# The shared expert of one expert stage computed in the route phase before it, with the route phase written out and five row buffers

### What does this kernel compute?

```python
def _L1_ffn_ref(hidden_states, gate_W, w1_e, w3_e, w2_e, w1_s, w3_s, w2_s):
    B, S, D, F, E, NS, K = (2, 128, 128, 512, 8, 8, 2)
    ...
    probs = softmax(flat @ gate_W.T)
    top_v, top_i = jax.lax.top_k(probs, K)          # two of eight experts
    ...
    g = silu(einsum('td,edf->etf', flat, w1_e))
    u = einsum('td,edf->etf', flat, w3_e)
    out_e = einsum('etf,efd->etd', g * u, w2_e)
    routed = einsum('te,etd->td', gates, out_e)
    gs = silu(einsum('bsd,ndf->nbsf', hidden_states, w1_s))
    us = einsum('bsd,ndf->nbsf', hidden_states, w3_s)
    shared = einsum('nbsf,nfd->bsd', gs * us, w2_s) / NS   # every token
    return 0.5 * shared + 0.5 * routed
...
x = x + 0.5 * _L1_ffn_ref(_layernorm(x), ...)       # route phase, expert stage
x = x + _L1_attn_ref(_layernorm(x), ...)            # attention stage
x = x + 0.5 * _L1_ffn_ref(_layernorm(x), ...)       # expert stage, final phase
```

### What was edited?

The route phase is written out for all sequences, without a loop, with row buffers five deep and a scatter semaphore for each buffer. It takes the rows of a sequence that it has transposed for the logits through the shared expert's up projections (256 tokens at a time), Silu, the product and the down projections, and adds the result to x. The first layer-1 expert stage has no shared blocks, and the attention stage behind it fetches two terms instead of three. The shared expert's weights are loaded in the load phase. The second layer-1 expert stage keeps its shared blocks. The core of the diff:

```diff
-W1_PIECE = (EXPERTS + 1) * W1 // SEQS
+W1_PIECE = EXPERTS * W1 // SEQS
...
+ROWS_DEEP = 5
...
             sp.dma_start(c.w[:, 0:EXPERTS * W0], t["w0"]).then_inc(c.weights, 16)
+            sp.dma_start(c.w[:, EXPERTS * W1:], t["w1"][:, EXPERTS * W1:]).then_inc(c.shared_weights, 16)
...
 def route_phase(nc, c, t, n):
...
-        rt = Route(ph, c, 1)
-        hT_ps, logit_ps, count_ps = c.ps[:, 0, :], c.ps[:, 1, :], c.ps[:, 2, :]
+        rt = Route(ph, c, 1, ROWS_DEEP)
+        sg = ph.sb("s_sg", [P, CHUNKS, 2 * P])
+        hid = ph.sb("s_hid", [P, CHUNKS, 2 * P])
+        hT_ps, logit_ps, count_ps, y_ps = c.ps[:, 0, :], c.ps[:, 1, :], c.ps[:, 2, :], c.ps[:, 7, 0:2 * D]
+        up_ps = [c.ps[:, 3 + 2 * w:5 + 2 * w, :].rearrange("p a (f q) -> p (a f) q", f=2) for w in range(2)]
...
+        bodies = range(SEQS + 4)
...
         def _(sp):
-            def body(i, r):
-                f.fetch(nc, sp, i, r)
-                rt.scatter_shared(nc, sp, i - 2, (r - 2) % DEEP)
+            for i in bodies:
+                f.fetch(nc, sp, i, i % DEEP)
...
         def _(pool):
-            def body(i, r):
-                f.rsqrt(nc, pool, i - 1)
-                rt.name_rows(nc, pool, i - 1, (r - 1) % DEEP, DEEP)
-                rt.scatter(nc, pool, i - 3, (r - 3) % DEEP)
...
+            for i in bodies:
+                rt.scatter(nc, pool, i - 3, (i - 3) % ROWS_DEEP)
+                f.rsqrt(nc, pool, i)
+                rt.name_rows(nc, pool, i, i % ROWS_DEEP, ROWS_DEEP)
...
         def _(dve):
+            def normalise(b):
+                dve.wait_ge(f.rs_steps.sem, f.rs_steps.after(b))
+                if b >= ROWS_DEEP:
+                    dve.wait_ge(*rt.sent(b - ROWS_DEEP))
...
+            def middle(b):
+                dve.wait_ge(s_silu.sem, s_silu.after(b))
+                dve.wait_ge(s_up.sem, s_up.after(b))
+                if b >= 1:
+                    dve.wait_ge(s_down.sem, s_down.after(b - 1))
+                nc.vector.tensor_tensor(hid[:, :, :], sg[:, :, :], up_ps[1], ALU.mult).then_inc(s_hid.sem, 1)
+
+            def add_shared(b):
+                dve.wait_ge(s_down.sem, s_down.after(b))
+                x = c.X[:, 2 * b:2 * b + 2, :]
+                nc.vector.scalar_tensor_tensor(x, y_ps.rearrange("p (k d) -> p k d", k=2), 0.25 / EXPERTS, x, ALU.mult,
+                                               ALU.add).then_inc(s_added.sem, 1)
+
+            for i in bodies:
+                if live(i - 1):
+                    normalise(i - 1)
+                if live(i - 2):
+                    middle(i - 2)
+                f.combine(nc, dve, i, i % DEEP)
+                if live(i - 3):
+                    add_shared(i - 3)
                 for part in range(rt.choice_parts):
-                    rt.choices(nc, dve, i - 2, (r - 2) % DEEP, logit_ps, part)
-                    rt.take_slots(nc, dve, i - 3, r, count_ps, part)
...
+                    rt.choices(nc, dve, i - 1, (i - 1) % ROWS_DEEP, logit_ps, part)
+                    rt.take_slots(nc, dve, i - 2, (i - 2) % ROWS_DEEP, count_ps, part)
...
         def _(act):
...
+            for i in bodies:
+                rt.take_hT(nc, act, i - 1, hT_ps)
+                rt.double(nc, act, i - 1, (i - 1) % ROWS_DEEP)
+                if live(i - 1):
+                    act.wait_ge(s_up.sem, s_up.after(i - 1, 1))
+                    if i >= 2:
+                        act.wait_ge(s_hid.sem, s_hid.after(i - 2))
+                    nc.scalar.activation(sg[:, :, :], up_ps[0], ACT.Silu).then_inc(s_silu.sem, 1)
+                rt.gate_exp(nc, act, i - 1, (i - 1) % ROWS_DEEP)
...
         def _(pe):
...
+            at = EXPERTS * W1
+            pe.wait_ge(c.shared_weights, 16)
+            for i in bodies:
+                b = i - 1
+                if live(b):
+                    rt.transpose(nc, pe, b, b % ROWS_DEEP, hT_ps)
+                    rt.logits(nc, pe, b, logit_ps)
+                    if b >= 1:
+                        pe.wait_ge(s_hid.sem, s_hid.after(b - 1))
+                    for w in range(2):
+                        for m in range(CHUNKS):
+                            ins = nc.tensor.matmul(up_ps[w][:, m, :], c.w[:, at + w * FF + m * P:at + w * FF + (m + 1) * P],
+                                                   rt.hT[:, :], start=True, stop=True)
+                        ins.then_inc(s_up.sem, 1)
+                b = i - 2
+                if live(b):
+                    pe.wait_ge(s_hid.sem, s_hid.after(b))
+                    if b >= 1:
+                        pe.wait_ge(s_added.sem, s_added.after(b - 1))
+                    for k in range(2):
+                        for m in range(CHUNKS):
+                            ins = nc.tensor.matmul(y_ps[:, k * D:(k + 1) * D], hid[:, m, k * P:(k + 1) * P],
+                                                   c.w[:, at + 2 * FF + m * D:at + 2 * FF + (m + 1) * D], start=m == 0,
+                                                   stop=m == CHUNKS - 1)
+                    ins.then_inc(s_down.sem, 1)
+                b = i - 1
+                if live(b):
+                    rt.counts(nc, pe, b, b % ROWS_DEEP, count_ps)
...
-                  lambda n: moe_phase(nc, c, t, n, 1),
-                  lambda n: attention_phase(nc, c, t, n, [("band", 3, 1)]),
-                  lambda n: moe_phase(nc, c, t, n, 1),
+                  lambda n: moe_phase(nc, c, t, n, 1, 0),
+                  lambda n: attention_phase(nc, c, t, n, [("band", 2, 1)]),
+                  lambda n: moe_phase(nc, c, t, n, 1, TILES),
```

In the expert stage, the pads, the table and the first loads wait for one another in this order when there are no shared blocks:

```diff
-                if i + 5 == (6 if layer else 0):
+                if i + 5 == (6 if shared else 0):
                     pad()
```

More of the change, by code:

```diff
@@ L58 @@
 HALF = P // 2
-SHARED_BLOCKS = (0, TILES)
-BLOCKS = tuple(SHARED_BLOCKS[n] + (n + 1) * TILES + EXPERTS - 1 for n in range(2))
+ROUTED_BLOCKS = tuple((n + 1) * TILES + EXPERTS - 1 for n in range(2))
 BIG = 1.0e30
@@ L65 @@
 KEPT = 8
-LEAD = 7
+ROWS_DEEP = 5
 TURN = 8
@@ L180, in allocate @@
     c.weights = ctx.enter_context(nc.semaphore("weights"))
+    c.shared_weights = ctx.enter_context(nc.semaphore("shared_weights"))
     return c
@@ L256, in _ @@
                 ins.then_inc(split, 1)
[L259 to L267, removed]
 def live(b):
@@ L332, in __init__ @@
         self.c, self.terms, self.twice = c, terms, twice
-        if terms == 3:
-            self.y = c.A[:, 0:6 * DEEP, :].rearrange("p (r k t) d -> p r k t d", r=DEEP, k=3)
+        if terms > 1:
+            self.y = c.A[:, 0:2 * terms * DEEP, :].rearrange("p (r k t) d -> p r k t d", r=DEEP, k=terms)
         else:
@@ L345, in __init__ @@
         self.y_landed = ph.count("y_landed", 16 * terms)
-        self.stat_steps = ph.chain("stat_steps", {0: 2, 1: 3, 3: 5}[terms])
+        self.stat_steps = ph.chain("stat_steps", {0: 2, 1: 3, 2: 4, 3: 5}[terms])
         self.rs_steps = ph.chain("rs_steps", 8 if twice else 2)
@@ L375, in combine @@
             stand_apart(dve, ch, b)
-        if self.terms == 3:
+        if self.terms > 1:
             for k in range(2):
@@ L383, in combine @@
                 dve.wait_ge(ch.sem, ch.so_far(b))
-            ch.step(nc.vector.scalar_tensor_tensor(x, self.y[:, r, 2, :, :], 0.25 / EXPERTS, x, ALU.mult, ALU.add))
-            dve.wait_ge(ch.sem, ch.so_far(b))
-            stand_apart(dve, ch, b)
+            if self.terms == 3:
+                ch.step(nc.vector.scalar_tensor_tensor(x, self.y[:, r, 2, :, :], 0.25 / EXPERTS, x, ALU.mult, ALU.add))
+                dve.wait_ge(ch.sem, ch.so_far(b))
+                stand_apart(dve, ch, b)
         for t in range(2):
@@ L434, with __init__ @@
 class Route:
-    def __init__(self, ph, c, layer):
+    def __init__(self, ph, c, layer, deep=DEEP):
         self.c, self.layer, self.k = c, layer, layer + 1
         E = EXPERTS
-        self.rows = ph.sb("rows", [P, DEEP, 2, self.k, ROW])
+        self.rows = ph.sb("rows", [P, deep, 2, self.k, ROW])
         self.stats = ph.sb("r_stats", [P, 2, ph.nc.vector.BN_STATS_DIM])
@@ L446, in __init__ @@
         self.mx, self.mx2, self.tie = ph.sb("mx", [P, 2]), ph.sb("mx2", [P, 2]), ph.sb("tie", [P, 2])
-        self.best, self.next = ph.sb("best", [P, DEEP, 2, E], BF16), ph.sb("next", [P, DEEP, 2, E], BF16)
-        self.both = ph.sb("both", [P, DEEP, 2, E], BF16) if layer else self.best
-        self.ex, self.sum = ph.sb("ex", [P, DEEP, 2, E]), ph.sb("sum", [P, 2])
+        self.best, self.next = ph.sb("best", [P, deep, 2, E], BF16), ph.sb("next", [P, deep, 2, E], BF16)
+        self.both = ph.sb("both", [P, deep, 2, E], BF16) if layer else self.best
+        self.ex, self.sum = ph.sb("ex", [P, deep, 2, E]), ph.sb("sum", [P, 2])
         self.others = ph.sb("others", [P, 2, E])
@@ L454, in __init__ @@
         self.choice_parts, self.slot_parts = (7, 5) if layer else (3, 4)
-        self.idx = ph.sb("s_idx", [P, DEEP, 2, 2], I32)
+        self.idx = ph.sb("s_idx", [P, deep, 2, 2], I32)
         self.stat_steps = ph.chain("r_stat_steps", 2)
```

(64 more changed lines are left out.)

### Where does the old version spend its time?

One profiled execution on the slowest core, in us unless ns is written; L12 is line 12 of the kernel. 1 busy time (PEld: TensorE's weight loads), 2 busy tenths in 40 slices (PEclk: granted clock), 3 DMA queues, 4 the chain that ended last, 5 costly groups with the idle time before them and its releaser, 6 DMA issues. The chain is left out here.

```text
span 2396.2 us, 53971 instructions
## 1 busy us (share of the span) xinstructions
PE 1835.7 (77%) x19288; PEld 1375.5 (57%) x19288; DVE 1369.7 (57%) x4022; ACT 1035.2 (43%) x1914; POOL 871.6 (36%) x1185
## 2 busy tenths in 40 slices
PE   0688784939999887874932499995598887699992
PEld 0345444925555454443921499994254454699991
DVE  2799953226666789963256434442478886334445
ACT  0477662415555667752411124442154444234440
POOL 3354522422222345422446433332234443233330
PEclk9799987959999989987955699997699999799996
DMA  6434311234444333411234211111444441111115
GB/s 214 104 91 113 97 28 44 58 78 110 102 103 102 96 105 88 116 36 38 63 107 123 67 49 50 49 50 45 106 116 121 120 115 38 51 48 48 50 48 148
DMA packets 233168, 199.78 MB, mean 83 GB/s; under 512 B 27323, under 2 KB 208699, under 8 KB 232722
## 3 DMA queue, kind: packets, MB, share of 16 engines
q1 hardware_dynamic: 204626, 158.48, 26.2%
q0 software_dynamic: 15232, 31.62, 4.0%
q10 hardware_dynamic: 13056, 6.29, 0.9%
HBM read 107.52 MB, written 93.08 MB: 84 GB/s over the span
## 5 line engine op out<-in xcount | busy, mean ns | idle before, releaser
L889 ACT ACTIVATE prob<-ps 128x1024 f32<-128x1024 f32 (+2 forms) x512 | 454.4, 888 | 332.6 <-PE ps L1192 330.0
L1025 DVE TENSOR_REDUCE m<-ps 128x4 f32<-128x1024 f32 (+1 forms) x384 | 416.7, 1085 | 153.9 <-PE ps L1174 146.1
L1609 POOL DMA_INDIRECT outs<-y,x_in x284 | 271.6, 956 | 546.4 <-DVE y L1543 545.8
L1639 PE MATMUL ps<-xT,ws 128*128 128x128 f32 x2896 | 361.2, 276 | 0.0
L1639 PEld LDWEIGHTS ps<-xT,ws 128*128 128x128 f32 x2896 | 349.4, 193 | 2.4
L1530 DVE TENSOR_TENSOR hidT<-sg,ps 128x512 f32<-128x512 f32 x206 | 141.5, 687 | 335.2 <-ACT sg L1552 335.2
L1655 PE MATMUL ps<-w,hidT 128*128 (+1 forms) x2272 | 300.3, 275 | 1.2 <-DVE hidT L1530 1.2
L1655 PEld LDWEIGHTS ps<-w,hidT 128*128 128x128 f32 x2272 | 276.0, 192 | 1.7 <-issue 1.6
L1552 ACT ACTIVATE sg<-ps 128x512 f32<-128x512 f32 x206 | 123.0, 597 | 336.8 <-PE ps L1639 336.8
L1174 PE MATMUL ps<-k,q 48*128 48x256 bf16 (+2 forms) x2304 | 194.3, 258 | 90.3 <-DVE m L1025 68.9
L1210 PE MATMUL ps<-prob,v 128*32 128x256 f32 (+4 forms) x4608 | 255.1, 342 | 0.4
(11 more groups left out here) (294 smaller groups left out, 2843.3 us busy)
## 6 DMA issues: line engine op xcount, KB each, us to landing
parts<-part SPq DMA_DIRECT2D x128, 192.0 KB
q<-parts SPq DMA_DIRECT2D x128, 192.0 KB, 3.4
k<-parts SPq DMA_DIRECT2D x128, 192.0 KB, 4.4
x_in<-rows SPq DMA_DIRECT2D x284, 66.0 KB, 1.9
parts<-part SPq DMA_DIRECT2D x128, 128.0 KB
parts<-part SPq DMA_DIRECT2D x128, 64.0 KB
w<-in_w SPq DMA_DIRECT2D x16, 432.0 KB, 4.1
A<-outs SPq DMA_DIRECT2D x48, 128.0 KB, 2.7
```

The lines of the kernel that those rows point to most:

```text
L889: nc.scalar.activation(prob[:, unit % 4, :, 0:width], second_ps[:, :, 0:width], ACT.Exp, scale=SCALE).then_inc(exp_done.sem, 1)
L1025: ins = nc.vector.reduce_max(m[:, :, :, u], first_ps[:, :, 0:kind.first_width].rearrange("p h (t k) -> p t h k", t=2), AX)
L1609: nc.gpsimd.indirect_dma_start(out=c.outs[:, :], out_offset=bass.IndirectOffsetOnAxis(ap=x_in[:, i % TURN, D:D + 1].bitcast(I32), axis=0), ...
L1639: ins = nc.tensor.matmul(up[w][:, f * P:(f + 1) * P], weights[:, f * P:(f + 1) * P], xT[:, (i + 1) % 4, :], start=bool(layer), stop=bool(l ...
```

### How long did it take before?

| | |
|---|---|
| time, median of 3 runs | 2389.33 us (2386.4 to 2393.3) |
| the profiled execution's own time | 2397.99 us |
| its span in the trace | 2396.2 us |
| PE busy | 1835.7 us (77%) |
| DVE busy | 1369.7 us (57%) |
| ACT busy | 1035.2 us (43%) |
| POOL busy | 871.6 us (36%) |
| moved by DMA | 199.78 MB |

### Did it help?

Faster: a run takes 3.9% less time than it did.

The changed kernel takes 2298.12 us (median of 4 runs, 2290.04 to 2302.93) against 2391.32 us (4 runs, 2386.4 to 2394.73): a ratio of 0.9608, 95% interval 0.9571 to 0.9646, some 93 us less.

A forecast was written before the change was run, and what follows sets the result against it. TensorE was taken to bound the first layer-1 expert stage and to become the route phase's limit. The terms -90 + 11 + 36 - 2 = -45 us gave 2344 us, range 2314 to 2376 us, chance of faster 0.88.

The forecast's parts named there:

- The blocks are worth 90 us in the expert stage: First layer-1 expert stage: 32 shared blocks of 25 matmuls, 113 ns each, all on the path, leave it, about -90 us.
- its start costs 11 us without them: Start of the first layer-1 expert stage: pads and table, no longer hidden by shared blocks, come first, about +11 us.
- Five buffers take the wait for scatters away: Route phase: row buffers wait for scatters; five remove that wait, and GpSimd's four scatters with the rsqrt stay under 8 us.
- The route phase goes from 7.3 to 9.7 us a sequence and gives back 36 us: Route phase: the moved shared work adds 2.4 us a sequence over 15 intervals, +36 us.
- TensorE becomes the limit: Route phase: TensorE sets the pace, about 9 us a sequence at the high clock and 14.8 at the low.
- The projections: Route phase: sixteen double-width and sixteen single-width matmuls a sequence, 5.4 us at full clock or 11.3 at the low.
- Transpose, hT, logits and counts: Route phase: these stand in series with the projections, about 3.5 us a sequence.
- A part of the projections runs at the low clock: Route phase: most projections run at the high clock, so a sequence is taken at 9.7 us rather than 9.
- at worst all of them: Route phase: waits keep the clock low, 14.8 us a sequence, 112 us given back, 2420 us; chance of slower 0.07.
- The attention stage gains 2 us: Attention stage behind the first layer-1 expert stage: one fetch and addition fewer per sequence, about -2 us.

### Why the prediction had the side and not the size

It was predicted that the kernel would become 45 us faster; it became 93 us faster (2391.32 to 2298.12 us). The main cause of the measured outcome is that 32 blocks of shared expert left a stage in which TensorE was busy all the time (the stage went from 293.2 to 215.0 us), while the route phase that took the same arithmetic over had TensorE idle for three quarters of the time and became no longer: 109.4 us before, 105.5 us after, from the first to the last rows. Two runs show the first half by themselves: with the route phase rewritten and no shared arithmetic in it, the kernel took 2376.05 us with the shared blocks in the expert stage (and with them the store of their rows and the third term) and 2294.77 us without, 81 us less.

- **The blocks are worth 90 us in the expert stage, and its start costs 11 us without them: right.** The stage lost 78.3 us. From its first table step to its first up projection it went from 2.7 to 13.4 us, so the blocks themselves were worth 89 us.
- **Five buffers take the wait for scatters away: right.** With three buffers in the changed kernel a sequence took 8.05 us instead of 7.03, and the kernel 2310.18 us.
- **The route phase goes from 7.3 to 9.7 us a sequence and gives back 36 us: wrong, and this is the step that failed.** It went to 7.03 us, which is 40 us of the 48 us by which the forecast missed. That TensorE becomes the limit was right: it is busy 93% of the loop and waits only for ScalarE's copy of the transposed rows (hT), half a microsecond a sequence. The projections were priced well, too: 5.3 us from the first up instruction to the counts, where 5.4 were predicted. What was mis-sized is what stands in series with them. Transpose, hT, logits and counts were put at 3.5 us, for which no rows were given. The trace before has 2.5 us for them, at the clock of 0.50, besides the counts' wait for the ranking. In the new loop they take 1.6 us (6.92 - 5.34): the two transposes 0.42 us where the trace before had 0.69, the logits 0.61 where it had 1.02, and the ranking goes on while TensorE works on the projections. So the sum at the high clock should have been 7 us, not 9; over 15 intervals that is 28 of the 40 us, and about half of that could be read in the trace before.
- **A part of the projections runs at the low clock (9.7 us instead of 9.0), at worst all of them (14.8 us, 2420 us in all): wrong.** Only the first sequence did: its sixteen up instructions took 6.44 us, those of the second 3.72 us, and behind that the granted clock was 1.00. The allowance of 0.7 us a sequence is another 10 of the 40 us. The shared expert raises the clock by its own work: with the arithmetic left out it was 0.50 between 1232 and 1320 us, and the median of a transpose was 433 ns, where the changed kernel had 306. This also shortened the chain that every sequence passes.
- **What the arithmetic costs in its new place.** With it left out of the changed kernel, a sequence took 6.63 us, 0.40 us less, and GpSimd's scatters set the pace; whole runs show no difference (2294.77 us). With the route phase alone rewritten and the shared expert left where it was, a sequence also took 6.64 us and the kernel was 0.5% faster than before (2376.05 against 2388.29 us). So the rewriting gave about 10 us and the arithmetic took about 6 us of it back, for 89 us in the other stage. In the prediction the rewriting had no price of its own.
- **The attention stage gains 2 us: too small.** It gained 10 us. With a third fetch and addition put back, 7 us of it came back in the trace (whole runs 2306.47 us). Sixteen additions of 0.42 us are 6.7 us, which suggests that each is on the path of its sequence; no run tried the fetch without the addition, and the other 3 us of the 10 are not accounted for.

The stretch up to the route phase was 3.8 us shorter in the trace after; over six traces it varied between 1207.8 and 1220.9 us with the length of the traced execution, so it is not counted as gain. The arithmetic was not tried in a route phase with the old loop, so whether it needs the rewriting is open.

### What carries over to other kernels?

Here work that took 89 us in one stage added 6 us to a neighbouring one, rewritten for it, whose engine was waiting for others. So look for a neighbouring stage that has the operands on chip and that engine idle, rather than for a faster way to do the work where it is. When a stage gets such work, price the engine's own chain anew, at the clock that the new load brings and with the waits that the new work fills, instead of adding the work to the old chain; and take each term from rows, the small ones too: here the step that failed rested on a term without rows. Look also at what the moved result saves its reader: here a fetch and an addition per sequence were worth 7 us.

### What did the runs show of the hardware?

TensorE's clock in the route phase went with the load: granted 0.50, its lower level of 1.2 GHz, with the engine 28% busy (24.36 of 88 us, arithmetic left out), and 1.00, that is 2.4 GHz, with it 93% busy (85.38 of 92 us); with the arithmetic in, only the first sequence's up projections took the longer time (6.44 us, then 3.72). The Trainium skill, page "TensorE: Matmul & The Clock Gate", Part 1, says that a monitor of how busy the array is switches its clock between these two; the trace agrees, with 0.50 and 1.00 in the two kernels.

A Silu and an Exp in every sequence cost two table loads of 1.28 us on ScalarE, off the path here: ScalarE was busy 59.56 of 92 us in the loop. The Trainium skill, page "ScalarE: Activation LUTs", section "What ACT_TABLE_LOAD costs", puts every switch at a load of 1283 ns and a drain of 1380 ns; the trace agrees with the load, and shows no drain: in one sequence Silu ends at 1271.23 us, the load runs from 1271.25 to 1272.53, and Exp begins at 1272.55.

```profile
...
1270.21 1.02 ACT L1416 ACTIVATE s_sg<-ps 128x1024 f32<-128x1024 f32 x1 [0.72 <-PE ps L1432]
1271.25 1.28 ACT L598 ACT_TABLE_LOAD   x1
1272.55 0.22 ACT L598 ACTIVATE ex<-ex 128x16 f32<-128x16 f32 x1
...
```
